# The opening of a graph layer rewritten as one block that works in half-column units of the adjacency

**Trace summary.** The page is one execution under the profiler, slowest core; times in us unless marked ns, Lnnn a source line. Parts: engine busy times, 40 slices in busy tenths (PEclk is TensorE's granted clock), DMA queues, the critical chain, the costliest instruction groups (busy, mean ns, idle before and its releaser), DMA issues. The chain is left out here.

```text
span 866.1 us, 12669 instructions
## 1 busy us (share of the span) xinstructions
PE 801.3 (93%) x3711; PEld 653.2 (75%) x3711; DVE 662.4 (76%) x1392; ACT 460.1 (53%) x722; POOL 291.3 (34%) x293
## 2 busy tenths in 40 slices
PE   4899999999999999999999999999999978887883
PEld 2688888887788888887888888888888867665662
DVE  5788767778976776888776778866666666899897
ACT  2444444486344445863444468544444327988872
POOL 5226000006870000089500001840000033788886
PEclk9899999999999999999999999999999967999997
DMA  9922223122612223134213221221001028464433
GB/s 304 331 93 86 68 90 108 68 92 68 206 67 91 98 78 115 61 97 157 91 67 109 91 96 55 91 68 37 18 18 36 0 74 230 141 180 142 121 91 92
DMA packets 73375, 89.29 MB, mean 103 GB/s; under 512 B 4404, under 2 KB 57094, under 8 KB 73350
## 3 DMA queue, kind: packets, MB, share of 16 engines
q1 hardware_dynamic: 68870, 76.51, 27.2%
q0 software_dynamic: 2880, 10.49, 4.0%
q10 hardware_dynamic: 1600, 2.00, 0.6%
HBM read 74.44 MB, written 14.55 MB: 103 GB/s over the span
## 5 line engine op out<-in xcount | busy, mean ns | idle before, releaser
L454 PE MATMUL ps_agg<-a_mat,nat_hi 128*128 128x512 f32 x640 | 251.2, 392 | 0.0
L454 PE MATMUL ps_agg<-a_mat,nat_lo 128*128 128x512 f32 x640 | 249.6, 390 | 0.0
L454 PEld LDWEIGHTS ps_agg<-a_mat,nat_hi 128*128 128x128 f32 x640 | 120.6, 188 | 24.9
L454 PEld LDWEIGHTS ps_agg<-a_mat,nat_lo 128*128 128x128 f32 x640 | 120.5, 188 | 24.8
L718 DVE SCALAR_TENSOR_TENSOR cand<-ps_hn,bias_hh,cand 128x512 f32<-128x512 f32 x80 | 60.0, 750 | 74.3 <-ACT cand L604 73.8
L635 ACT ACTIVATE hT_hi<-hT 128x512 fp32r<-128x512 f32 x64 | 40.5, 632 | 139.7 <-DVE hT L760 139.7
L391 POOL DMA_DIRECT2D x_dram<-xbuf x6 | 5.7, 943 | 317.9 <-DVE xbuf L684 317.9
L620 ACT ACTIVATE cand<-cand,bias_ih 128x512 f32<-128x512 f32 x80 | 58.0, 725 | 97.0 <-DVE cand L721 97.0
L604 ACT ACTIVATE cand<-ps_r,bias_rz 128x512 f32<-128x512 f32 x80 | 55.0, 688 | 81.8 <-PE ps_r L472 80.8
L768 DVE TENSOR_TENSOR hT_lo<-hT,hT_hi 128x512 fp32r<-128x512 f32 x64 | 48.1, 752 | 43.8 <-ACT hT_hi L635 43.8
L472 PE MATMUL ps_in<-agg_hi,w_cur 128*128 128x512 f32 x160 | 70.1, 438 | 0.0
(11 more groups left out here) (204 smaller groups left out, 1758.1 us busy)
## 6 DMA issues: line engine op xcount, KB each, us to landing
a_raw<-in_adj_dram SPq DMA_DIRECT2D x52, 512.0 KB, 3.3
w_cur<-wc_dram SPq DMA_DIRECT2D x38, 384.0 KB, 3.6
a_next<-in_adj_dram SPq DMA_DIRECT2D x12, 512.0 KB, 7.1
xn<-in_x_dram SPq DMA_DIRECT2D x8, 512.0 KB, 3.9
xbuf<-in_x_dram POOLq DMA_DIRECT2D x8, 512.0 KB, 4.3
z_in<-z_dram SPq DMA_DIRECT2D x8, 512.0 KB, 4.3
w_raw<-in_L_ffn_W_dram SPq DMA_DIRECT2D x32, 128.0 KB, 2.2
z_res<-z_dram SPq DMA_DIRECT2D x8, 512.0 KB, 4.6
```

The costliest lines, as they stand in the source:

```text
L454: mm = nc.tensor.matmul(ps_agg[h][:], part[lane][:, k, :], a_mat[lane][:, k, half(h)], start=(k == 0 and part is nat_hi), stop=(k == KB - ...
```

**Starting point.**

| what | value |
|---|---|
| median time of 3 runs | 868.44 us (867.79 to 869.61) |
| span of the profiled execution | 866.1 us |
| busy PE / DVE / ACT / POOL | 93% / 76% / 53% / 34% |
| PE busy, 10 to 15 us | 4.37 us of 5 |
| PE busy, 15 to 20 us (granted clock 0.85) | 2.59 us of 5 |
| PE busy, 20 to 25 us (granted clock 0.50) | 0.93 us of 5 |
| PE busy, 25 to 30 us (granted clock 0.63) | 4.59 us of 5 |
| PE busy, 30 to 100 us (granted clock 1.00) | 70 us of 70 |
| DVE busy, 15 to 20 / 20 to 25 us | 3.84 / 4.46 us of 5 |

**Computes.**

```python
A = (adj != 0).astype(x.dtype)              # adj: (8, 1024, 1024)
h = layernorm(x)                            # x: (8, 1024, 128)
for l in range(5):
    m = jnp.einsum('bnd,de->bne', h, weight[l])
    agg = jnp.einsum('bij,bid->bjd', A, m)
    gi, gh = agg @ w_ih.T + b_ih, h @ w_hh.T + b_hh
    r = sigmoid(gi_r + gh_r); z = sigmoid(gi_z + gh_z)
    n = tanh(gi_n + r * gh_n)
    h = (1 - z) * n + z * h
x = x + h * mask[..., None]
x = x + ffn(layernorm(x))                   # router over 8 experts, top 2 of each batch
```

**Modification.** The separate block at the front is gone; its work is put into the main block. The adjacency of the first two batches is loaded as 16 units, each of two row blocks and one half of the columns (128 partitions x 2 x 512, still 512 KB), in the order batch, half, row blocks; nine tiles hold them, so more are in flight. Lane 0's x is loaded, normalised and turned in halves, and the aggregation waits for its units one by one. VectorE compares 12 of the units, GpSimd the four odd ones of the second batch, with a two-step comparison (`is_equal` 0, then `is_equal` 0). The second batch's x is normalised on ScalarE, with GpSimd making scale and shift, in place of eight GpSimd operations. The weight products of layers 1 to 4 are slipped in between the gate products of the first slots; GpSimd rounds and splits them after its last comparison, and SyncE stores them after that. The slots of the opening are written out in an order of their own.

```diff
+            x_half_rstd = sb("x_half_rstd", [P, KB])
+            x1_rstd, x1_shift = sb("x1_rstd", [P, KB]), sb("x1_shift", [P, KB])
+            w_gru_nat = sb("w_gru_nat", [P, 2, 3, D])
+            w_ih_nat, w_hh_nat = w_gru_nat[:, 0], w_gru_nat[:, 1]
+            w_nat, w_T = sb("w_nat", [P, LAYERS, D]), sb("w_T", [P, LAYERS, D])
+            w_ihT = sb("w_ihT", [P, G])
+            mask_nat = sb("mask_nat", [B * KB, P])
+            wc_stage = [None] + [sb(f"wc_stage{n}", [P, 2 * G]) for n in range(1, LAST)] + [w_gru_nat[:].rearrange("p s g d -> p (s g d)")]
...
+            first_a = ([a_raw[:, r] for r in range(2)] + [exact(a_next[:, 4 * r:4 * r + 4, :]).rearrange("p c n -> p (c n)") for r in range(4)]
+                       + [xbuf[n][:].rearrange("p k d -> p (k d)") for n in range(2)] + [z_nat[:].rearrange("p k d -> p (k d)")])
+            FIRST = len(first_a)
+            FIRST_UNITS = 2 * KB
+            def first_tile(u):
+                return first_a[u if u < FIRST else 2 + (u - FIRST)]
+            def first_parts(u):
+                return u // KB, u // (KB // 2) % 2, u % (KB // 2)
...
-            with ExitStack() as stage0:
...
+            POOL_UNITS = tuple(range(KB + 1, 2 * KB, 2))
+            def compare_unit(vec, u, done_sem):
+                vec.wait_ge(first_loaded[u], 16)
+                lane, h, j = first_parts(u)
+                dst = a_mat[lane][:, 2 * j:2 * j + 2, h * HW:(h + 1) * HW]
+                src = first_tile(u).rearrange("p (k n) -> p k n", n=HW)
+                if u in POOL_UNITS:
+                    ins = vec.tensor_scalar(dst, src, 0.0, 0.0, ALU.is_equal, ALU.is_equal)
+                else:
+                    ins = vec.tensor_scalar(dst, src, 0.0, None, ALU.not_equal)
+                ins.then_inc(done_sem, 1)
...
-                    for c in range(CHUNKS - 2, CHUNKS):
-                        sp.wait_ge(a_compared, c - 5)
-                        sp.dma_start(a_first[c % 6], adj_rows[c * P:(c + 1) * P, :]).then_inc(first_loaded[c % 6], 16)
+                    for h in range(2):
+                        sp.dma_start(xn[0][:, hblocks(h), :], batch(x, 0)[:, hblocks(h), :]).then_inc(x_half_loaded[h], 16)
+                    for u in range(FIRST_UNITS):
+                        lane, h, j = first_parts(u)
+                        if u >= FIRST:
+                            wait_unit(sp, 2 + (u - FIRST))
+                        if u == KB:
+                            sp.dma_start(xn[1][:], batch(x, 1)).then_inc(x_second_loaded, 16)
+                        sp.dma_start(first_tile(u).rearrange("p (k n) -> p k n", n=HW),
+                                     adj[lane, 2 * j * P:(2 * j + 2) * P, half(h)].rearrange("(k p) n -> p k n", p=P)).then_inc(first_loaded[u], 16)
...
+                    sp.wait_ge(wc0_split, 1)
+                    sp.dma_start(wc_dram[0], exact(w_cur[0][:])).then_inc(wc_stored, 16)
+                    for n in range(1, LAYERS):
+                        sp.wait_ge(wc_split, n)
+                        sp.dma_start(wc_dram[n], wc_stage[n][:, :]).then_inc(wc_stored, 16)
                     sp.wait_ge(wc_stored, 16 * LAYERS)
...
+                    pool.wait_ge(consts_ready, 4)
+                    inverse_deviation(pool, mv1[0][:, 0:HK, :], x_half_rstd[:, 0:HK], first_stats, 1, first_rstd, 1, first_rstd)
+                    inverse_deviation(pool, mv1[0][:, HK:KB, :], x_half_rstd[:, HK:KB], stats_done, 1, norm_step, 1, norm_step)
+                    pool.wait_ge(wc0_split, 1)
+                    nc.gpsimd.tensor_copy(w_cur[1][:], exact(w_cur[0][:])).then_inc(w_cur_loaded[1], 16)
+                    inverse_deviation(pool, mv1[1], x1_rstd, stats_done, 2, norm_step, 3, norm_step)
+                    pool.wait_ge(norm_step, 4)
+                    nc.gpsimd.tensor_tensor(x1_shift[:], mv1[1][:, :, 0], x1_rstd[:], ALU.mult).then_inc(x1_scaled, 1)
+                    pool.wait_ge(x1_scaled, 1)
+                    nc.gpsimd.tensor_scalar(x1_shift[:], x1_shift[:], -1.0, None, ALU.mult).then_inc(x1_scaled, 1)
+                    for u in POOL_UNITS:
+                        compare_unit(pool, u, pool_compared)
+                    for n in range(1, LAYERS):
+                        pool.wait_ge(wc_raw, n)
+                        nc.gpsimd.tensor_copy(wc_stage[n][:, 0:G].bitcast(F32R), wc_stage[n][:, G:2 * G]).then_inc(wc_hi_done, 1)
+                        pool.wait_ge(wc_hi_done, n)
+                        nc.gpsimd.tensor_tensor(wc_stage[n][:, G:2 * G], wc_stage[n][:, G:2 * G], wc_stage[n][:, 0:G],
+                                                ALU.subtract).then_inc(wc_split, 1)
+                    pool.wait_ge(a_compared, FIRST_UNITS)
...
+                    def combine(n):
+                        nc.tensor.matmul(ps_wc[n][:, 0:G], w_T[:, n, :], w_ihT[:], start=True, stop=True).then_inc(wc_mm, 1)
+                    def aggregate_units(lane, h, nat_count, units):
+                        for j in units:
+                            if j == 0:
+                                pe.wait_ge(nat_ready, nat_count)
+                            if j == HK // 2:
+                                pe.wait_ge(nat_ready, nat_count + 1)
+                            wait_unit(pe, (2 * lane + h) * HK + j)
+                            for k in (2 * j, 2 * j + 1):
+                                for part in (nat_hi, nat_lo):
+                                    mm = nc.tensor.matmul(ps_agg[h][:], part[lane][:, k, :], a_mat[lane][:, k, half(h)],
+                                                          start=(k == 0 and part is nat_hi), stop=(k == KB - 1 and part is nat_lo))
+                            if j == HK - 1:
+                                mm.then_inc(agg_done, 1)
+                    pe.wait_ge(ident_ready, 1)
+                    pe.wait_ge(w_ih_loaded, 16)
+                    for g in range(3):
+                        tr = nc.tensor.transpose(ps_in[:, g * D:(g + 1) * D], w_ih_nat[:, g, :], ident[:])
+                    tr.then_inc(turned_on_pe, 1)
+                    pe.wait_ge(w_nat_loaded, 16)
+                    for n in range(LAYERS - 1):
+                        tr = nc.tensor.transpose(ps_r[:, n * D:(n + 1) * D], w_nat[:, n, :], ident[:])
+                    nc.tensor.transpose(ps_hn[:, 0:D], w_nat[:, LAYERS - 1, :], ident[:]).then_inc(turned_on_pe, 1)
+                    pe.wait_ge(x_normed, 1)
+                    x_to_features(0, 0)
+                    pe.wait_ge(w_hh_loaded, 16)
+                    for g in range(3):
+                        tr = nc.tensor.transpose(ps_z[:, g * D:(g + 1) * D], w_hh_nat[:, g, :], ident[:])
+                    tr.then_inc(turned_on_pe, 1)
+                    pe.wait_ge(w_turned, 3)
+                    combine(0)
+                    aggregate_units(0, 0, 1, range(0, HK // 2))
+                    pe.wait_ge(x_normed, 2)
+                    x_to_features(0, 1)
+                    pe.wait_ge(mask_loaded, 16)
+                    nc.tensor.transpose(ps_hn[:, 0:B * KB], mask_nat[:], ident[0:B * KB, 0:B * KB]).then_inc(mask_turned, 1)
+                    aggregate_units(0, 0, 1, range(HK // 2, HK))
+                    pe.wait_ge(mask_copied, 1)
+                    pe.wait_ge(hh_split, 1)
+                    def combine_first():
+                        pe.wait_ge(wc0_split, 1)
+                        combine(1)
+                    def combine_second():
+                        pe.wait_ge(agg_split, 1)
+                        combine(2)
+                    gates(0, 0, 0, True, lambda: None, combine_first)
+                    pe.wait_ge(wc_raw, 1)
+                    aggregate_units(0, 1, 1, range(HK))
+                    gates(1, 0, 1, False, lambda: None, combine_second)
+                    combine(3)
+                    pe.wait_ge(cand_done, 2)
+                    combine(4)
+                    pe.wait_ge(ln1_done[1], 1)
+                    pe.wait_ge(hT_ready[0], 2)
+                    pe.wait_ge(hT_hi_done[0], 4)
                     for h in range(2):
-                        x_to_features(0, h)
-                    pe.wait_ge(a_compared, KB)
-                    aggregate(0, 0, 1)
-                    aggregate(0, 1, None)
-                    slot(0, 0, 0, "head")
-                    slot(0, 0, 1, "head")
+                        x_to_features(1, h)
+                    pe.wait_ge(wc_raw, 2)
+                    aggregate_units(1, 0, 3, range(HK))
+                    pe.wait_ge(wc_raw, 4)
+                    aggregate_units(1, 1, 3, range(HK // 2))
+                    pe.wait_ge(hT_ready[1], 1)
+                    state_to_tokens(1, 1)
+                    aggregate_units(1, 1, 3, range(HK // 2, HK))
...
+                    act.wait_ge(turned_on_pe, 1)
+                    nc.scalar.activation(w_ihT[:], ps_in[:, 0:G], ACT.Copy).then_inc(w_turned, 1)
+                    act.wait_ge(x_normed, 1)
                     new_x_tokens(0, 0)
```

(211 more changed lines are left out.)

150 lines of the change are left out of this document (33 added, 117 removed).

**Estimate beforehand.** TensorE was taken to bound the kernel from the main block on. Its own lead was 11 us; the chain through GpSimd and the next x gave slot 2's state at 54.4 against 61.59 us, so 7 us gained: 861.5 us, range 856.5 to 867.

**After the run.** The kernel now needs 0.68% more time.

The changed kernel takes 874.82 us (870.97 to 875.64, 5 runs) where the kernel before takes 868.03 us (867.27 to 869.61, 5 runs): ratio 1.0068, 95% interval 1.0054 to 1.0081. The ratio is worked out over all the runs and comes to some 5.9 us, 0.7% slower; the two medians lie 6.8 us apart. The prediction was 7 us faster.

The account below looks back on a forecast made before the run.

Parts of the forecast that it names:

- the forecast gain of 0.8 per cent: Whole kernel: 7 us faster through an earlier start of TensorE's unbroken stretch, to 861.5 us.
- the step on TensorE's lead: Opening: first aggregation could start near 12 us, transfers hold the opening's end, so TensorE alone could be 11 us ahead.
- TensorE bounds the kernel once it runs unbroken, so the opening's shift is kept: Main block: TensorE runs without a gap from 25.41 to past 62 us; starting this stretch earlier is the gain.
- TensorE alone could be 11 us ahead: Up to slot 2's state: TensorE's own work takes 36.9 us; the first aggregation could start near 12 us.
- The transfers set the end of the opening, 31 to 33 us for the last unit: Opening: about 10.2 MB at 352 GB/s take 29 us, with the start 31 to 33 us for unit 15.
- GpSimd takes 2 us a unit and is done at 35 us: GpSimd's comparisons: estimated 2 us a unit, from two-input work of 512 elements at 1.28 us; last done at 35 us.
- Rounding and splitting take 2 us for each product: GpSimd after its last comparison: four weight products at an estimated 2 us each, ending at 43 us.
- The stores take 2 us and the load of x 3.9 us: After the weight products: stores 2 us, only then the next x, 3.9 us, reaching 49 to 50 us.
- From x to slot 2's state 4.5 us: VectorE, from statistics on the next x to slot 2's state: 4.5 us, ending at 54.4 us against 61.59 before.
- The gain is the smaller of the two leads: Opening: of TensorE's 11 us lead and the other chain's lead, the smaller, 7 us, is gained and kept.
- the chain named: GpSimd's comparisons, weight products, stores, load of next x, VectorE to slot 2's state: ending at 54.4 us.
- The strongest way to the other side: GpSimd up to 7 us a unit, slot 2's state 11 us late, 880 us; slower by over 0.2% had chance 0.09.

**Why the prediction was wrong.**

The main cause of the slowdown: the next pair's x could only be loaded after GpSimd had compared four units and then rounded four weight products, and GpSimd was too slow and too late for it. The changed kernel took 874.8 us against 868.0 (ratio 1.0068). With VectorE comparing all the units the ratio was 1.0018; with GpSimd still comparing, but the load of x issued ahead of the stores of the weight products, it was 1.0034; with both edits 1.0014. Each ratio is to the kernel before on the same chip, and uncertain by some 0.1 per cent. So the comparisons on GpSimd carry some 0.5 of the 0.68 per cent. With the load of x ahead they carry only 0.2 (1.0034 against 1.0014), so some 0.3 act through that load. How they do is seen in the trace: VectorE stood 3.06 us for x, and slot 2's state was turned at 68.0 instead of 62.3 us.

That explains why the kernel got slower, and not why the forecast gain of 0.8 per cent stayed out: with both edits the ratio is still above 1. There the step on TensorE's lead failed, the second in this list.

- **TensorE bounds the kernel once it runs unbroken, so the opening's shift is kept.** Right, with the other sign: 7.4 us late at the sixth slot's turning (94.18 against 86.81 us), 7.2 us late at the end of the span.
- **TensorE alone could be 11 us ahead.** Wrong. The first aggregation did start 14.8 us early, at 12.2 us (27.0 before), and TensorE was busy 4.92 and 5.00 us in the two windows from 15 to 25 us, where it had been busy 2.59 and 0.93. The forecast took the work behind that to be what it was before, and without waits. From the start of the first aggregation to the turning of slot 2's state TensorE had needed 35.3 us, without a wait. Now it took 55.8: 12.1 us are waits, and the other 43.7 are 8.4 us more than before. Of these, 3.9 us are four weight products that now stand in between; the rest is for the most part the turning of x and matmuls that follow each other after 0.43 us instead of 0.23, at the start of the stretch and behind waits. 12.1 and 8.4 less 14.8 are the 5.7 us by which slot 2's state was turned late.
- **The longest of these waits, 5.85 us, was for the candidate of slot 1.** The forecast had left out the chain of the second batch's normalisation, which now stands in the middle of slot 1: statistics on VectorE at 25.6 to 28.3 us, behind other work of that engine; scale and shift on GpSimd until 32.0; eight scalings with the gate of slot 1 between them, and the rounding, on ScalarE until 37.0; the rests on VectorE; then the candidate. With VectorE comparing all units and the load of x ahead of the stores this wait was 6.76 us and the ratio 1.0014; with those statistics moved some 4 us forward on top it was 3.68 us and the ratio 0.9996. TensorE also waited for the candidate only because the weight product of layer 4 stands ahead of the second batch and overwrites what the candidate reads: the second batch's x was scaled at 35.8 us and its rests were done at 37.8, and TensorE began to turn it at 40.58. No run moved that product, so what it costs is open. A second wait, 3.01 us for unit 14, was one of order on VectorE as well.
- **The transfers set the end of the opening, 31 to 33 us for the last unit.** Some 2 to 4 us short: it was issued at 31.66 us, when VectorE had compared the unit that lay in its tile, and took 3.8 us to land. And the transfers set nothing: with their comparisons moved forward in VectorE's order both last units were ready by 45.2 us, and TensorE then waited 2.40 us for the rest of an aggregation instead (ratio 0.9987).
- **GpSimd takes 2 us a unit and is done at 35 us.** Wrong twice, and this step made most of the slowdown. A unit took 3.65 us: 2.77 for one step of comparison, 0.9 for the second. And the four were taken as if each ran when it arrived; they ran one after the other from 32.0 us on, since GpSimd reaches them only after scale and shift of the second batch. The end was 46.5 us, 11.5 us later than forecast. The estimate came from additions of 512 elements at 1.28 us, another operation with two inputs. The Trainium skill (GPSIMD Engine Reference, 4.1 Engine selection) calls operations with one input "roughly line-rate" on GpSimd. No run here bears that out for this comparison: VectorE does the same unit in 0.69 us.
- **Rounding and splitting take 2 us for each product.** Right: 7.85 us for the four.
- **The stores take 2 us and the load of x 3.9 us.** Short: 2.9 us from the issue of the last store to the issue of x, and 6.1 us until VectorE began on x. Two loads for `xbuf`, issued by GpSimd at 54.25 us, and a second load of x fell into the same stretch.
- **From x to slot 2's state 4.5 us.** Right: 63.31 to 67.85 us.
- **The gain is the smaller of the two leads.** The right rule, and the chain named was the one that ended last. By its measured terms the state came out at 67.85 against 61.59 us; TensorE turned it 5.7 us late (68.00 against 62.29), as before it had come to it only 0.7 us after it was ready. What it left out is the clock: the granted clock was 0.86 from 70 to 80 us, and the next turning came another 1.6 us late.
- **The strongest way to the other side was GpSimd's pace.** It was this mechanism that made most of the slowdown, with 3.65 us a unit and not the 7 us that it was priced at (eight times the 991 ns that it cites are 7.9, and the chain behind 53 us adds up to 71.4 us, not to 73). It had been given a chance of 0.09; with a unit's duration taken from an operation of another kind, it deserved far more.

**What to carry to other kernels.**

When work is handed to an engine that seems idle, look at what else stands behind it in that engine's order, and follow that to the end: here a store, a wait of SyncE on all stores, and a load that had nothing to do with either. Issue a load ahead of waits that it doesn't need. And an opening that starts TensorE's aggregations 15 us earlier is worth only as much as the chains that run on the other engines; list them, one for each slot, before adding up TensorE's work.

**What the runs showed of the hardware that was not expected.**

A comparison in two steps over 128x1024 took GpSimd 3.62 to 3.66 us, in one step 2.76 to 2.95 us, where VectorE took 0.68 to 0.69 us for one step.

Operations of VectorE and GpSimd slow each other, and only some of them. VectorE and GpSimd of the changed kernel, at 50 to 55 us:

```profile
50.13 0.99 DVE L207 TENSOR_SCALAR a_mat<-xbuf 128x1024 fp32r<-128x1024 f32 x1
51.04 1.49 DVE L923 TENSOR_TENSOR diff<-hT,cand 128x512 f32<-128x512 f32 x1
...
53.48 1.38 DVE L928 TENSOR_TENSOR hT<-cand,gate_z 128x512 f32<-128x512 f32 x1
54.77 0.68 DVE L910 TENSOR_TENSOR agg_lo<-ps_agg,agg_hi 128x512 fp32r<-128x512 f32 x1
```

```profile
49.53 1.04 POOL L371 CAST wc_stage<-wc_stage 128x384 fp32r<-128x384 f32 x1
50.66 1.33 POOL L373 TENSOR_TENSOR wc_stage<-wc_stage 128x384 f32<-128x384 f32 x1
```

With VectorE comparing all units GpSimd has no arithmetic left at this point, and the same two operations of VectorE took 0.69 us each:

```profile
52.71 0.69 DVE L923 TENSOR_TENSOR diff<-hT,cand 128x512 f32<-128x512 f32 x1
...
54.23 0.69 DVE L928 TENSOR_TENSOR hT<-cand,gate_z 128x512 f32<-128x512 f32 x1
```

GpSimd's cast took 0.50 us at 46.46 us. The rest of the aggregation, with one input in PSUM, ran at its usual 0.68 us, but when GpSimd had gone quiet. The two most slowed here have two inputs in SBUF; that such operations contend is what the Trainium skill (GPSIMD Engine Reference, 1. Specifications) states of the SBUF interfaces shared by the two engines, and this trace agrees, as far as it shows it. The cost here is some 1.5 us ((1.49 - 0.69) + (1.38 - 0.69)) on the way to slot 1's state.

Two inputs are not the whole of it. VectorE's comparison of unit 14, with one input, took 0.99 us beside GpSimd's cast and subtraction. Where GpSimd compared in one step, a comparison of VectorE beside it took 1.53 us and that of GpSimd 2.95 instead of 2.77:

```profile
37.86 1.53 DVE L207 TENSOR_SCALAR a_mat<-a_next 128x1024 fp32r<-128x1024 f32 x1
```

Beside GpSimd's comparisons in two steps (32.0 to 46.5 us of the changed kernel) nothing of VectorE was slowed: a comparison took 0.69 us at 37.74 us, and two subtractions with both inputs in SBUF took 1.29 us together at 36.52 us. What sets the one case apart from the other stays open.
